# Routing and shared expert of a post-norm MoE layer: scatters ordered by rank of expert, shared output staged through DRAM

## Chip, cores, metric

One core of a Trainium2 chip. The metric is the device time of one execution in microseconds; the kernel before has a median of 1143.25 us over three runs (1142.96 to 1143.93).

## What is computed

```python
x = layernorm(x + attention(x))                 # x: 2 x 1024 tokens, width 512
scores = sigmoid(gate_w @ x) + gate_b           # 16 experts
weights, indices = top_k(scores, 4); weights /= weights.sum(-1)
shared = (silu(x @ w1_shared) * (x @ w3_shared)) @ w2_shared          # hidden width 352
routed = sum over the 4 chosen: weight * (silu((x @ w1[e]) * (x @ w3[e])) @ w2[e])
out = layernorm(x + shared + routed)
```

Attention has one head of width 512 with an added bias from a second, 128-wide attention. All of it is in float32, made of two parts (high and low) and three matmuls per product.

## The kernel before

Every float32 product is three matmuls: high x high, high x low, low x high (`product`, L1185 to L1189). The high part is a rounded copy (ScalarE, or GpSimd for weights), the low part the subtraction (DVE `lo_part`, L831, or GpSimd).

**Attention** runs to about 434 us and leaves 16 tiles of 128 tokens in `acc`. The second batch's eight tiles are normalised on DVE (L1007 to L1013), transposed on TensorE (`second_x1`) and split on ScalarE and DVE.

**Shared expert and router** share TensorE. The 352 hidden channels are three chunks (SHC = 3), the 2048 tokens four quarters (NBLK = 4) of 512, which gives 12 units (`UNITS`, L331): first the four of chunk 0, then two a quarter. `hidden(u)` (L1407) is 24 matmuls of 128x512, the projection with w1 and then with w3; ScalarE applies silu in place of a copy (`shared_silu`), DVE multiplies (`shared_mul`), ScalarE and DVE split the result (`shared_hi`, `shared_lo`) and `down(d)` (L1421) is 12 matmuls into banks 4 to 7. The first chunk has 32 spare columns; 16 of them hold the router's weights, so rows 0 to 15 of its w1 result are the logits. `logits_copy` takes them out, `logits_back` transposes them, `router_scores` applies the sigmoid, and `router_choice(nb)` (L1023, DVE) finds the four experts of each token of a quarter and sorts them by expert number. After all four, `ranks` (L1434) counts with matmuls the place of each token within its expert, and `dispatch` (L1056, DVE) computes `pos`, the row of each (token, choice) in a list sorted by expert in which each expert starts on a multiple of 128 rows, and `tab`, the expert of each block.

**GpSimd** splits the nine pieces of the shared weights, makes the small constants (L498 to L512), splits the eleven pieces of expert 0 (`split_expert(0)`, L514) and then issues 64 scatters (L523), 16 tiles times 4 choices, tile by tile, from `acc` to `sorted_tokens_dram`. Semaphore `sc_st[nb]` counts those of a quarter. Then it splits experts 1 to 15 into a ring of four slots; from expert 4 on it waits for the last block of the expert four before (L533). At the end it gathers 64 times (L548) from `expert_rows_dram`, adding into `acc`: round k takes the k-th choice of all tiles and waits until `y_cp` has reached `last + 3` (L540), which stands for the landing of the last block of expert 12 + k.

**Evacuation.** After each quarter's third `down`, DVE adds the four banks to `acc` (`evacuate`, L1095). As the scatters read `acc`, it waits first for that quarter's 16 scatters, and the next quarter's first `down` waits for it (`acc_ok`, L1426). Its place in DVE's queue is ahead of the next unit's low parts, so those wait too.

**Block loop.** There are 79 blocks of 128 rows (MAXB = 79), some of them empty. ScalarE waits for all scatters (L794), then loads blocks from DRAM (`load_block`, ring of four, up to five ahead), evicts the transposed tokens (`block_x_hi`), the hidden layer and the result (`block_store`, scaled by the routing weight and stored to `expert_rows_dram`, ring of four semaphores). TensorE per block (L1545 to L1558): 12 matmuls of w1, three transposes of the block before, 12 matmuls of w3, four transposes of the block after, 9 matmuls of the block before.

**End.** Pairs of tiles are normalised: statistics on DVE (L1174), square root and scaling on ScalarE (L822, L825), after ScalarE has seen the last result land (L817), then stored.

## Time and profile before

| | |
|---|---|
| median of three runs | 1143.25 us |
| the profiled execution | 1143.66 us, span 1141.9 us |
| TensorE matmul | 1068.3 us busy, 94% of the span |
| TensorE weight load | 933.0 us, 82% |
| DVE | 453.5 us, 40% |
| ScalarE | 383.3 us, 34% |
| GpSimd | 582.0 us, 51% |
| mean granted TensorE clock | 0.974 |

The span runs from the first instruction to the last. Busy shares are means over all stages; matmuls are pipelined, so a busy TensorE need not be at its peak. "Chain" below is the chain of work that ended last, followed back from the last instruction; "issue" in it is time for which the profile shows no wait. L12 is line 12 of the kernel before; many matmuls have one line, L1188, since a helper issues them.

### The profile page before, as it was taken

To read this page: it belongs to the slowest core of one execution; us is meant where nothing else is said; L and a number is where in the kernel's file an instruction comes from. 1 tells how busy PE (TensorE), PEld (TensorE's weight loads), DVE (VectorE), ACT (ScalarE), POOL (GpSimd) and SP (SyncE) were. 2 spreads that over 40 slices of the span, in tenths; PEclk is the share of its full clock that TensorE was granted. 3 is DMA by queue.
4 is the path that set the end of the run, shared out by engine and by line. 5 is a ranking of instruction groups with operands and counts; after the bars stand their busy time and mean duration, and the time that the engine had idled before them with its cause. 6 is when DMAs were issued, how large, how long until landed. Compare 5 with 4: busy or idle time off the path is not lost.

```text
span 1141.9 us, 17395 instructions
## 1 busy us (share of the span) xinstructions
PE 1068.3 (94%) x5689; PEld 933.0 (82%) x5689; DVE 453.5 (40%) x980; ACT 383.3 (34%) x702; POOL 582.0 (51%) x573
## 2 busy tenths in 40 slices
PE   7999999999999999779489999999999999999980
PEld 6888888888888887558389999999999999999970
DVE  5356344436634448932223323322332333322225
ACT  4234222233422235211023333333333333333335
POOL 3120500032030029577899708867388994288854
PEclk9999999999999999989889999999999999999995
DMA  6200375510027993255556535555455664399969
GB/s 204 97 15 1 102 258 184 221 48 10 1 95 260 327 308 88 68 201 202 207 171 178 152 105 155 173 148 170 128 163 162 185 184 123 99 195 220 217 124 252
DMA packets 85601, 177.01 MB, mean 155 GB/s; under 512 B 11921, under 2 KB 39569, under 8 KB 84369
## 3 DMA queue, kind: packets, MB, share of 16 engines
q10 hardware_dynamic: 23584, 83.50, 21.6%
q1 hardware_dynamic: 47600, 58.59, 17.6%
q0 software_dynamic: 14336, 33.82, 12.7%
q8 instruction: 54, 0.88, 0.3%
q14 instruction: 27, 0.21, 0.1%
HBM read 131.83 MB, written 85.78 MB: 191 GB/s over the span
## 4 chain that ended last, share of the span: by engine, by line
PE 71%; POOL 15%; issue 7%; DVE 4%; DMA 2%; ACT 1%; POOLq 0%; SPq 0%; ACTq 0%
PE ps L1188 63%; POOL acc L548 8%; POOL sorted_tokens_dram L523 6%; PE ps L1511 2%; PE ps L1526 2%; PE ps L1354 1%; PE ps L1320 1%; PE ps L1194 1%; DVE R L834 1%; POOL R L478 1%; DMA acc<-expert_rows_dram,pos 1%; DVE acc L882 1%; POOL R L476 1%; DMA acc<-_attn_hidden_states_dram 0%; DVE small L1041 0%
## 5 line engine op out<-in xcount | busy, mean ns | idle before, releaser
L1188 PE MATMUL ps<-R 128*128 (+2 forms) x4683 | 1011.5, 370 | 19.4 <-DVE acc L1101 10.1
L1188 PEld LDWEIGHTS ps<-R 128*128 128x128 f32 (+1 forms) x4683 | 820.5, 190 | 136.0 <-issue 22.3
L834 DVE TENSOR_TENSOR R<-ps,R 128x512 fp32r<-128x512 f32 (+1 forms) x282 | 182.1, 651 | 423.5 <-ACT R L782 259.2
L476 POOL TENSOR_TENSOR R<-raw,ones 128x352 fp32r<-128x352 f32 (+2 forms) x176 | 149.8, 851 | 95.8 <-PE ps L1188 88.3
L478 POOL TENSOR_TENSOR R<-raw,R 128x352 fp32r<-128x352 f32 (+2 forms) x176 | 183.0, 1040 | 13.8
L439 POOL TENSOR_TENSOR R<-raw,ones 128x512 fp32r<-128x512 f32 x27 | 31.5, 1166 | 267.0 <-PE ps L1188 215.7
L548 POOL DMA_INDIRECT acc<-expert_rows_dram,pos x64 | 99.1, 1549 | 19.9 <-issue 18.3
L558 ACT ACTIVATE R<-ps 128x512 fp32r<-128x512 f32 x124 | 70.9, 596 | 99.6 <-PE ps L1354 47.7
L763 ACT ACTIVATE R<-ps 128x512 fp32r<-128x512 f32 x79 | 47.4, 600 | 162.2 <-PE ps L1511 162.2
L790 ACT ACTIVATE scratch<-ps,small 128x512 f32<-128x512 f32 x79 | 54.5, 689 | 99.9 <-PE ps L1188 91.2
L523 POOL DMA_INDIRECT sorted_tokens_dram<-acc,pos x64 | 65.1, 1017 | 32.1 <-issue 19.2
L1145 DVE TENSOR_TENSOR small<-small,ps 128x352 f32<-128x352 f32 x79 | 41.2, 521 | 70.0 <-PE ps L1188 70.0
L772 ACT ACTIVATE small<-ps 128x352 f32<-128x352 f32 x79 | 36.8, 466 | 95.1 <-PE ps L1188 95.1
L1511 PE MATMUL ps<-ident,R 128*128 128x128 f32 x316 | 47.8, 274 | 12.4 <-DMA R<-sorted_tokens_dram 12.4
L858 DVE TENSOR_REDUCE stat<-ps 128x1 f32<-128x1024 f32 x32 | 39.1, 1220 | 40.5 <-PE ps L1188 40.4
L1511 PEld LDWEIGHTS ps<-ident,R 128*128 128x128 f32 x316 | 39.6, 141 | 14.4 <-issue 12.8
L669 ACT ACTIVATE scratch<-ps,stat 128x1024 f32<-128x1024 f32 x16 | 17.9, 1118 | 90.0 <-DVE stat L860 90.0
L836 DVE SCALAR_TENSOR_TENSOR R<-ps,bcol,R 128x512 fp32r<-128x512 f32 x32 | 24.0, 749 | 40.7 <-ACT R L560 40.7
L776 ACT ACTIVATE small<-small 128x352 f32<-128x352 f32 x79 | 38.7, 490 | 2.0 <-DVE small L1145 2.0
L1526 PE MATMUL ps<-ident,small 128*128 128x128 f32 x237 | 38.7, 272 | 0.0
L782 ACT ACTIVATE R<-ps 128x384 fp32r<-128x384 f32 x79 | 38.4, 486 | 0.5 <-ACT scratch L790 0.5
L560 ACT ACTIVATE R<-ps,bcol 128x512 fp32r<-128x512 f32 x32 | 21.9, 686 | 47.6 <-PE ps L1188 47.6
(129 smaller groups left out, 490.5 us busy)
## 6 DMA issues: line engine op xcount, KB each, us to landing
raw<-in_L_ffn_w_routed_dram SPq DMA_DIRECT2D x128, 176.0 KB, 2.5
...
expert_rows_dram<-scratch ACTq DMA_DIRECT2D x79, 256.0 KB, 3.6
raw<-in_L_ffn_w_routed_dram SPq DMA_DIRECT2D x32, 256.0 KB, 2.7
acc<-_attn_hidden_states_dram SPq DMA_DIRECT2D x24, 256.0 KB, 4.4
raw<-in_L_attn_c_attn_w_dram SPq DMA_DIRECT2D x18, 256.0 KB, 6.3
out_dram<-acc SPq DMA_DIRECT2D x16, 256.0 KB, 4.9
```

The source lines that it names most:

```text
L476: nc.gpsimd.tensor_tensor(hi, src, ones[0:rows, :].to_broadcast([rows, width]), ALU.mult).then_inc(fw_hi, 1)
L478: nc.gpsimd.tensor_tensor(lo, src, hi.bitcast(f32), ALU.subtract).then_inc(fw_lo, 1)
L523: nc.gpsimd.indirect_dma_start(out=xs_dram, out_offset=bass.IndirectOffsetOnAxis(ap=at, axis=0), in_=rows[:, t, :], in_offset=None).then_i ...
L548: nc.gpsimd.indirect_dma_start(out=acc[:, t, :], out_offset=None, in_=ys_dram, in_offset=bass.IndirectOffsetOnAxis(ap=pos[:, n:n + 1], axi ...
L558: nc.scalar.activation(dst, src, ACT.Copy).then_inc(done, 1)
L763: nc.scalar.activation(RXT[:, 0], tiled(bank(2)), ACT.Copy).then_inc(xr_hi, 1)
L790: nc.scalar.activation(yring[b % 4], bank(4 + 3 * (b % 2)), ACT.Copy, scale=block_w[:, b:b + 1]).then_inc(y_cp, 1)
L834: nc.vector.tensor_tensor(dst, src, hi.bitcast(f32), ALU.subtract).then_inc(done, 1)
L1145: nc.vector.tensor_tensor(z[b % 2][:, 0:HID], z[b % 2][:, 0:HID], bank(1 + 5 * (b % 2))[:, 0:HID], ALU.mult).then_inc(z_mul, 1)
L1188: ins = nc.tensor.matmul(dst, lhs(a), rhs(b_), start=first and i == 0, stop=last and i == 2)
L1511: ins = nc.tensor.transpose(bank(2)[:, k * P:(k + 1) * P], xrows[b % 4][:, k * P:(k + 1) * P], ident[:, :])
L1526: ins = nc.tensor.transpose(bank(3)[:, c * P:(c + 1) * P], z[b % 2][:, c * P:(c + 1) * P], ident[:, :])
```

## The change

1. The projections with w1 of chunk 0 of all four quarters come before most of those with w3 (`first`, `third`), with banks of their own, so all logits are there sooner; the order of ScalarE's and DVE's work follows. The four router choices stand ahead of all shared products on DVE.
2. Half of the second batch's eight normalisations move from DVE to ScalarE (`norm_odd`).
3. Expert 0's eleven pieces are split on ScalarE and DVE, one or two beside each high and low part (`E0_AT`), no longer on GpSimd.
4. The scatters go rank by rank: all tiles' first choice (lowest expert number), then all second choices, and so on. Block b holds no row of a rank above b, so `load_block(b)` for b below 4 waits for the scatters of ranks up to b only. Load 2 stands ahead of block 0's first eviction, loads 3 to 6 in block 1.
5. `evacuate` copies the banks to five staging buffers (`STAGED`), ScalarE stores them to `shared_rows_dram`, and GpSimd adds them to `acc` with 16 accumulating DMAs after it has split expert 4.
6. The ring of result stores has two semaphores in place of four, so the last gathers wait for `last + 1`.

```diff
+    sh_dram = nc.dram_tensor("shared_rows_dram", (TILES * P, D), f32, kind="Internal").ap()
...
+        SW2[SHC - 1] = view(35840, 2, D)
+        HB = [view(at, 2, BLK) for at in (34816, 24576)]
...
+        lgT = [scratch[0:NE, 2 * BLK:3 * BLK], scratch[0:NE, 3 * BLK:4 * BLK], small[0:NE, 0, :], small[0:NE, 0, :]]
...
+        STAGED = [0, 4, 0, 4, 0, 1, 4, 0, 0, 1, 2, 4, 0, 1, 2, 3]
+
+        def staged(t):
+
+            if STAGED[t] == 4:
+                return small[:, :, 0:D // 2]
+            return scratch[:, D * STAGED[t]:D * (STAGED[t] + 1)].rearrange("p (h n) -> p h n", h=2)
+
+        def stored_through(t):
+
+            return 16 * sum(STAGED[i] == STAGED[t] for i in range(t + 1))
...
+        sc_st = [sem(f"sc_st{k}") for k in range(TOPK)]
...
+        y_st = [sem(f"y_st{s}") for s in range(2)]
+        ev_ok = sem("ev_ok")
+        sh_st = [sem(f"sh_st{s}") for s in range(5)]
...
+        UNIT_BANKS = [(0, 2), (1, 4), (3, 5), (6, 2), (0, 1)] + [((3, 0), (1, 2))[u % 2 == 0] for u in range(5, SHU)]
+
+        H_ORDER = [0, 1, 2, 4, 3] + list(range(5, SHU))
...
+        E0_AT = {1: [0], 2: [1], 3: [2], 4: [3], 5: [4], 6: [5], 7: [6], 8: [7], 9: [8, 9], 10: [10]}
...
-            split_expert(0)
-
             pool.wait_ge(xs_init, 16 * INIT_COPIES)
-            pool.wait_ge(x1_ok, TILES)
-            for nb in range(NBLK):
-                pool.wait_ge(pos_ok, nb + 1)
-                for t in range(nb * TPB, (nb + 1) * TPB):
-                    for k in range(TOPK):
-                        at = pos[:, TOPK * t + k:TOPK * t + k + 1]
-                        nc.gpsimd.indirect_dma_start(out=xs_dram, out_offset=bass.IndirectOffsetOnAxis(ap=at, axis=0),
-                                                     in_=rows[:, t, :], in_offset=None).then_inc(sc_st[nb], 16)
+            pool.wait_ge(x1_ok, TB + TB // 2)
+            pool.wait_ge(x1a_ok, TB // 2)
+            for k in range(TOPK):
+                for t in range(TILES):
+                    if k == 0 and t % TPB == 0:
+                        pool.wait_ge(pos_ok, t // TPB + 1)
+                    at = pos[:, TOPK * t + k:TOPK * t + k + 1]
+                    nc.gpsimd.indirect_dma_start(out=xs_dram, out_offset=bass.IndirectOffsetOnAxis(ap=at, axis=0),
+                                                 in_=rows[:, t, :], in_offset=None).then_inc(sc_st[k], 16)
             pool.wait_ge(tab_ok, 1)
             for e in range(1, NE):
                 if e == 1:
                     pool.wait_ge(h_mm, SHU)
+                    pool.wait_ge(fw_lo, SHP + PIECES)
                 elif e < NWS:
                     pool.wait_ge(o_mm, SHU)
                 else:
                     freed = pool.value_load(tab[0:1, MAXB + 1 + e - NWS:MAXB + 2 + e - NWS], min_val=1, max_val=MAXB + 1)
                     pool.wait_ge(blk_done, freed)
                 split_expert(e)
+                if e == NWS:
+
+                    for s in range(5):
+                        pool.wait_ge(sh_st[s], 16 * STAGED.count(s))
+                    for k in range(TOPK):
+                        pool.wait_ge(sc_st[k], 16 * TILES)
+                    for t in range(TILES):
+                        nc.gpsimd.dma_start(acc[:, t, :], sh_dram[t * P:(t + 1) * P, :], accum_op=ALU.add).then_inc(g_ld[t], 16)
...
                 e = NE - TOPK + k
                 last = pool.value_load(tab[0:1, MAXB + 1 + e:MAXB + 2 + e], min_val=1, max_val=MAXB + 1)
-                pool.wait_ge(y_cp, last + 3)
+                pool.wait_ge(y_cp, last + 1)
                 nc.gpsimd.tensor_tensor(lw[:, 0:1], ones[:, :], ones[:, :], ALU.mult).then_inc(y_in, 1)
                 pool.wait_ge(y_in, k + 1)
-                pool.wait_ge(acc_ok, NBLK)
                 for t in range(TILES):
-                    if k:
...
+                    rows_at = bass.IndirectOffsetOnAxis(ap=pos[:, n:n + 1], axis=0)
+                    pool.wait_ge(g_ld[t], 16 * (k + 1))
+                    nc.gpsimd.indirect_dma_start(out=acc[:, t, :], out_offset=None, in_=ys_dram, in_offset=rows_at,
                                                  compute_op=ALU.add).then_inc(g_ld[t], 16)
...
-                act.wait_ge(h_mm, u + 1)
                 if c:
...
+                    act.wait_ge(a_mm, u + 1)
+                    if nb >= 2:
+                        act.wait_ge(lt_ps, nb - 1)
...
-                if nb:
+                act.wait_ge(a_mm, nb + 1)
+                if nb == 3:
                     act.wait_ge(lt_ps, nb)
-                nc.scalar.activation(lgT, bank(2 * (nb % 2))[0:NE, :], ACT.Copy).then_inc(lg_cp, 1)
+                nc.scalar.activation(lgT[nb], bank(UNIT_BANKS[nb][0])[0:NE, :], ACT.Copy).then_inc(lg_cp, 1)
...
+                for i in E0_AT.get(d, []):
+                    n = SHP + i
+                    (hi, _), rows, width = piece_dst(0, i)
+                    act.wait_ge(wraw_ld[n % 3], 16 * (n // 3 + 1))
+                    nc.scalar.activation(hi, raw[0:rows, n % 3, 0:width], ACT.Copy).then_inc(fw_hi, 1)
+
+            def shared_store(nb):
+
+                for s in range(TPB):
+                    t = nb * TPB + s
+                    act.wait_ge(ev_ok, t + 1)
+                    act.dma_start(sh_dram[t * P:(t + 1) * P, :].rearrange("p (h n) -> p h n", h=2), staged(t)).then_inc(sh_st[STAGED[t]], 16)
...
-                act.wait_ge(lt_ps, nb + 1)
+                act.wait_ge(lt_ps, max(nb, 1) + 1)
...
+            def norm_odd(t):
+                nc.scalar.activation(acc[:, t, :], acc[:, t, :], ACT.Identity, bias=rstd[:, 0, t:t + 1],
+                                     scale=rstd[:, 2, t:t + 1]).then_inc(x1a_ok, 1)
...
-            shared_silu(0)
             logits_copy(0)
-            for t in range(TB):
+            act.wait_ge(nm_ok, BATCH)
+            norm_odd(TB + 1)
+            norm_odd(TB + 3)
+            logits_copy(1)
+            transposed_hi(3 * TB)
+            norm_odd(TB + 5)
+            norm_odd(TB + 7)
+            for t in range(1, TPB):
                 transposed_hi(3 * TB + t)
-            shared_silu(1)
-            logits_copy(1)
             router_scores(0)
             router_scores(1)
-            shared_silu(2)
+            for t in range(TPB, TB):
+                transposed_hi(3 * TB + t)
             logits_copy(2)
             router_scores(2)
+            logits_copy(3)
+            router_scores(3)
+            act.wait_ge(fw_lo, SHP)
+            shared_silu(0)
+            shared_silu(1)
+            shared_silu(2)
             shared_silu(3)
-            logits_copy(3)
             shared_hi(0)
-            router_scores(3)
             shared_silu(4)
             shared_hi(1)
...
             shared_hi(4)
+            shared_store(0)
             shared_silu(7)
...
+            shared_store(1)
             shared_silu(9)
...
+            shared_store(2)
             shared_silu(11)
             shared_hi(11)
...
             def load_block(b):
-                if b >= 4:
+                if b < TOPK:
+                    act.wait_ge(sc_st[b], 16 * TILES)
+                else:
                     act.wait_ge(w_ok, b - 3)
+                    act.wait_ge(xr_ps, b - 3)
                 act.dma_start(xrows[b % 4], xs_dram[b * P:(b + 1) * P, :]).then_inc(xs_ld[b % 4], 16)
...
+                    act.wait_ge(sh_st[4], 16 * STAGED.count(4))
...
 
                 act.wait_ge(blk_done, b + 2)
-                if b >= 4:
-                    act.wait_ge(y_st[b % 4], 16 * (b // 4))
+                if b < 4:
+                    act.wait_ge(sh_st[b], 16 * STAGED.count(b))
+                if b >= 2:
+                    act.wait_ge(y_st[b % 2], 16 * (b // 2))
...
-                act.dma_start(ys_dram[b * P:(b + 1) * P, :], yring[b % 4]).then_inc(y_st[b % 4], 16)
-
-            for nb in range(NBLK):
-                act.wait_ge(sc_st[nb], 16 * TPB * TOPK)
+                act.dma_start(ys_dram[b * P:(b + 1) * P, :], yring[b % 4]).then_inc(y_st[b % 2], 16)
+
             act.wait_ge(tab_ok, 1)
+            load_block(0)
+            load_block(1)
+            shared_store(NBLK - 1)
             act.wait_ge(ys_init, 16 * (TOPK + 1))
-            for b in range(4):
-                load_block(b)
+            load_block(2)
             block_x_hi(0)
-            load_block(4)
...
-                if b + 5 < MAXB:
+                if b == 1:
+                    for n in range(3, 7):
+                        load_block(n)
+                elif 1 < b < MAXB - 5:
                     load_block(b + 5)
                 if b:
                     block_store(b - 1)
-            for b in range(MAXB - 4, MAXB):
-                act.wait_ge(y_st[b % 4], 16 * (b // 4 + 1))
-            nc.scalar.activation(warm[:, :], ones[:, :], ACT.Copy).then_inc(y_cp, 4)
+            for b in range(MAXB - 2, MAXB):
+                act.wait_ge(y_st[b % 2], 16 * (b // 2 + 1))
+            nc.scalar.activation(warm[:, :], ones[:, :], ACT.Copy).then_inc(y_cp, 2)
...
+                if c == 0:
+                    dve.wait_ge(h_mm, H_ORDER.index(u) + 1)
...
-
-            for t in range(3):
-                norm_tile(TB + t, x1_ok)
-            shared_mul(0)
-            for t in range(TB):
-                if t + 3 < TB:
-                    norm_tile(TB + t + 3, x1_ok)
+                for i in E0_AT.get(d, []):
+                    n = SHP + i
+                    (hi, lo), rows, width = piece_dst(0, i)
+                    lo_part(fw_hi, n + 1, lo, raw[0:rows, n % 3, 0:width], hi, fw_lo)
+
+            norm_tile(TB, x1_ok)
+            norm_tile(TB + 2, x1_ok)
+            transposed_lo(3 * TB)
+            norm_tile(TB + 4, x1_ok)
+            norm_tile(TB + 6, x1_ok)
+            for t in range(1, TB):
                 transposed_lo(3 * TB + t)
...
-                ranks = bank(3)[:, 0:TILES * NE].rearrange("p (t e) -> p t e", t=TILES)
...
+                ranks = bank(7)[:, 0:TILES * NE].rearrange("p (t e) -> p t e", t=TILES)
...
+                    if nb == 0:
+                        shared_mul(3)
...
                 dve.wait_ge(o_mm, SHC * (nb + 1))
-                dve.wait_ge(sc_st[nb], 16 * TPB * TOPK)
                 for s in range(TPB):
                     t = nb * TPB + s
-                    last = nc.vector.tensor_tensor(acc[:, t, :], bank(4 + s), acc[:, t, :], ALU.add)
-                last.then_inc(acc_ok, 1)
-
-            shared_mul(1)
+                    if stored_through(t) > 16:
+                        dve.wait_ge(sh_st[STAGED[t]], stored_through(t) - 16)
+                    nc.vector.tensor_copy(staged(t), bank(4 + s).rearrange("p (h n) -> p h n", h=2)).then_inc(ev_ok, 1)
+
             router_choice(0)
-            shared_mul(2)
             router_choice(1)
-            shared_mul(3)
-            shared_lo(0)
             router_choice(2)
             router_choice(3)
+            shared_mul(0)
+            shared_mul(1)
+            shared_mul(2)
+            shared_lo(0)
+            dispatch()
             shared_mul(4)
             shared_lo(1)
-            dispatch()
             shared_mul(5)
             shared_lo(2)
             shared_lo(3)
...
-                    dve.wait_ge(g_ld[t], 16 * TOPK)
+                    dve.wait_ge(g_ld[t], 16 * (TOPK + 1))
...
-                pe.wait_ge(*((lg_sg, nb) if nb else (xt_lo, TB * (BATCH + 2))))
+                pe.wait_ge(*((lg_sg, nb) if nb >= 2 else (xt_lo, TB * (BATCH + 1))))
...
+            def project(u, w, bk, between=None):
+
+                nb, c = UNITS[u]
...
+                        between(k)
+                    ins = product(bank(bk), lambda i: w[c][:, i, k, :], lambda i: x1t(i, k, nb), k == 0, k == KD - 1)
+                return ins
+
+            def first(u, between=None):
+                project(u, SW1, UNIT_BANKS[u][0], between).then_inc(a_mm, 1)
+
+            def third(u, between=None):
+                project(u, SW3, UNIT_BANKS[u][1], between).then_inc(h_mm, 1)
+
...
-                if u >= 2:
+                if u >= 6:
...
-                for n, (w, bk) in enumerate(((SW1, 2 * (u % 2)), (SW3, 2 * (u % 2) + 1))):
-                    for k in range(KD):
-                        if between:
...
+                project(u, SW1, UNIT_BANKS[u][0], between)
+                project(u, SW3, UNIT_BANKS[u][1]).then_inc(h_mm, 1)
...
-                    pe.wait_ge(acc_ok, nb)
+                    pe.wait_ge(ev_ok, TPB * nb)
...
-                pe.wait_ge(h3_ok, 4)
...
-            pe.wait_ge(xt_lo, TB * (BATCH + 1))
-            pe.wait_ge(fw_lo, 2)
-            hidden(0)
-
             def second_x1(t):
 
-                pe.wait_ge(x1_ok, TB + t + 1)
+                pe.wait_ge(*((x1a_ok, t // 2 + 1) if t % 2 else (x1_ok, TB + t // 2 + 1)))
                 pe.wait_ge(xt_lo, xt_free(3 * TB + t))
...
+
+                def step(k):
...
+            pe.wait_ge(xt_lo, TB * (BATCH + 1))
+            pe.wait_ge(fw_lo, 1)
+            first(0)
+            first(1)
+            logits_back(0)
             pe.wait_ge(res_ok, TILES)
-            hidden(1, second_x1)
+            for t in range(TPB):
+                second_x1(t)
+            logits_back(1)
+            pe.wait_ge(fw_lo, 2)
+            third(0)
+            for t in range(TPB, TB):
+                second_x1(t)
             pe.wait_ge(xt_lo, TB * (BATCH + 1) + TPB)
-            hidden(2, back_at(0, 1))
+            first(2)
             pe.wait_ge(xt_lo, TB * (BATCH + 2))
-            hidden(3, back_at(None, 2))
+            first(3, back_at(2))
+            third(1, back_at(3))
+            third(2)
             pe.wait_ge(fw_lo, 5)
-            hidden(4, back_at(None, 3))
-            pe.wait_ge(lg_sg, NBLK)
-            pe.wait_ge(fw_lo, 3)
+            pe.wait_ge(h1_cp, 2)
+            hidden(4, ranks_at(2))
+            pe.wait_ge(h3_ok, 1)
+            third(3)
+            pe.wait_ge(fw_lo, 8)
+            pe.wait_ge(h1_cp, 5)
+            hidden(5)
+            pe.wait_ge(fw_lo, 9)
+            pe.wait_ge(h3_ok, 3)
+            pe.wait_ge(pos_ok, 1)
             down(0)
-            ranks()
-            pe.wait_ge(fw_lo, 8)
-            hidden(5, ranks_read)
-            pe.wait_ge(fw_lo, 6)
             down(1)
             hidden(6)
-            pe.wait_ge(fw_lo, 9)
             down(2)
             hidden(7)
             down(3)
@@ -1540,7 +1637,7 @@
...
-            pe.wait_ge(acc_ok, NBLK)
+            pe.wait_ge(ev_ok, TILES)
```

## Rows read from the trace of the kernel before

**Rows 1.** Page, part 4: chain that ended last, share of each engine.
```profile
PE 71%; POOL 15%; issue 7%; DVE 4%; DMA 2%; ACT 1%; POOLq 0%; SPq 0%; ACTq 0%
```
**Rows 2.** Chain of waits in the block loop: start us, us, what.
```profile
593.19 4.02 PE ps L1188 x21
...
599.89 4.02 PE ps L1188 x21
```
**Rows 3.** TensorE's order of time, 472 to 550 us: start, us, engine, what, idle before.
```profile
472.37 0.39 PE L1439 MATMUL ps<-crow 128*128 128x256 bf16 x1 [5.17 <-DVE crow L1047]
...
474.42 3.56 PE L1188 MATMUL ps<-R 128*128 128x512 f32 x12
479.83 19.32 PE L1188 MATMUL ps<-R 128*128 128x512 f32 x84 [1.85 <-DVE pos L1081]
506.54 39.84 PE L1188 MATMUL ps<-R 128*128 128x512 f32 x168 [7.40 <-DVE acc L1101]
549.04 8.42 PE L1188 MATMUL ps<-R 128*128 128x512 f32 x36 [2.66 <-DVE acc L1101]
```
**Rows 4.** Chain of waits, 480 to 573 us.
```profile
480.69 1.18 POOL sorted_tokens_dram L523
...
566.96 2.81 DMA R<-sorted_tokens_dram
...
571.03 0.61 ACT R L763
...
572.79 6.44 PE ps L1188 x24
```
**Rows 5.** The tail: chain row 1127.67, then order of time, 998 to 1142 us.
```profile
1127.67 8.44 DMA acc<-expert_rows_dram,pos
...
998.63 0.19 POOL L541 TENSOR_TENSOR lw<-ones 128x1 f32<-128x1 f32 x1 [19.52 <-ACT scratch L790]
...
1099.14 0.19 POOL L541 TENSOR_TENSOR lw<-ones 128x1 f32<-128x1 f32 x1 [10.74 <-ACT scratch L790]
...
1117.13 0.20 ACT L822 ACTIVATE rstd<-rstd 128x2 f32<-128x2 f32 x1
...
1119.50 0.20 ACT L822 ACTIVATE rstd<-rstd 128x2 f32<-128x2 f32 x1 [0.22 <-DVE rstd L866]
...
1137.91 1.52 ACT L825 ACTIVATE acc<-acc,rstd 128x512 f32<-128x512 f32 x2 [0.43 <-DVE rstd L873]
```
**Rows 6.** GpSimd and DVE in order of time, 445 to 488 us.
```profile
445.90 0.09 POOL L512 MEMSET GWT<- 128x1 f32 x1
...
448.96 0.61 DVE L1029 TENSOR_TENSOR small<-small,gb 128x64 f32<-128x64 f32 x1 [2.13 <-ACT small L712]
...
454.35 0.50 DVE L1054 TENSOR_SCALAR crow<-crow 128x16 f32<-128x16 f32 x1
...
469.57 0.23 DVE L1029 TENSOR_TENSOR small<-small,gb 128x64 f32<-128x64 f32 x1
...
473.04 0.17 DVE L1054 TENSOR_SCALAR crow<-crow 128x16 f32<-128x16 f32 x1
...
475.24 0.42 DVE L1062 TENSOR_REDUCE bst<-ps 128x16 f32<-128x256 f32 x1
...
487.74 0.09 DVE L1093 MEMSET small<- 128x32 f32 x1
```
**Rows 7.** Page, part 6, stores of block results; one scatter on GpSimd.
```profile
expert_rows_dram<-scratch ACTq DMA_DIRECT2D x79, 256.0 KB, 3.6
...
522.75 1.45 POOL L523 DMA_INDIRECT sorted_tokens_dram<-acc,pos  x1 [0.30 <-issue]
```
**Rows 8.** Windows: stretch, us, busy of PE, PEld, DVE, ACT, POOL, PEclk, DMA share, GB/s.
```profile
573.00:579.00 6.00, 6.00 (x24) 6.00 (x25) 0.00 (x0) 0.46 (x1) 5.76 (x7) 0.59 0.51 149
```
**Rows 9.** GpSimd in order of time: first pieces of experts 4 and 5.
```profile
635.62 0.78 POOL L476 TENSOR_TENSOR R<-raw,ones 128x352 fp32r<-128x352 f32 x1 [5.72 <-PE ps L1188]
...
689.26 0.78 POOL L476 TENSOR_TENSOR R<-raw,ones 128x352 fp32r<-128x352 f32 x1 [31.54 <-PE ps L1188]
```

68 lines of the change are left out of this document (30 added, 38 removed).

## Prediction

> **What bounds the kernel now.** I read the chain of waits first [rows 1]: 71% of it is TensorE, 15% GpSimd, 7% issue. The engine views place the GpSimd parts: one between attention and the loop over the 79 expert blocks, one at the end. In the block loop the chain is TensorE back to back, 6.70 us a block [rows 2]. Between them (434 to 573 us) TensorE has the shared expert: 432 matmuls at 0.230 us (84 in 19.32), with four stalls inside, 5.17, 1.85, 7.40 and 2.66 us [rows 3]. Two wait for the router's chain on DVE; the two at 506.54 and 549.04 wait for an evacuation of PSUM into acc, which may not touch acc before that quarter's scatters have landed. The last 36 matmuls end at 557.46; the loop's first starts at 572.79, since block 0 is loaded only when all 64 scatters have landed [rows 4]. From the first scatter (480.69) to that load (566.96) are 86.3 us, about 1.28 us each. So today **routing sets when the loop starts**. At the end GpSimd gathers 64 times; the last round is released at 1099.14, after 10.7 us of waiting for the last expert's rows to be in DRAM [rows 5].
>
> **Logits first, expert 0's split moved.** A router choice took 5.9 us beside GpSimd's splitting (448.96 to 454.85) and 3.65 us without (469.57 to 473.21) [rows 6]. GpSimd ends its setup at 446.0 [rows 6] and then, expert 0's eleven pieces having gone to ScalarE and DVE, idles until the scatters. DVE's work ahead of the choices shrinks (four of eight normalisations go to ScalarE), so I let them start at 446.0: 4 x 3.65 gives 460.6, with the last mask 0.9 earlier, 459.7. TensorE comes to the ranks sooner: before it had issued 132 matmuls by 467.2 (472.37 less 5.17), now 90, so 467.2 - 42 x 0.230 = 457.5, less 0.8 for the eight transposes, which no longer sit one by one between matmuls: 456.7. **Stall 3.0 us** (was 5.17). Ranks take 2.05 (472.37 to 474.42): 461.8. DVE does three products and one low part at 0.69, to 463.4, and 5.45 us after its first dispatch step comes the first scatter (475.24 to 480.69): **468.8 instead of 480.7**.
>
> DVE then waits for unit 3's second projection inside dispatch: 18 matmuls to 465.9, 12 more to 468.7, its product to 469.5. The rest of dispatch took 8.0 us (479.8 to 487.8) [rows 6]: 477.5. Unit 4's product and its high and low halves (0.7 + 0.65 + 0.7) end at 479.6. TensorE has done unit 5 and the first down product at 477.0: **stall 2.6 us**.
>
> **Shared output through DRAM.** Evacuation becomes a copy to a staging buffer, so neither 7.40 nor 2.66 remains. But quarter 0 uses two buffers for four tiles, and tiles 2 and 3 wait for the stores of 0 and 1. A 256 KB store lands 3.6 us after issue [rows 7]. The landing lies between nothing (four copies of 0.7) and the 8.44 us of the last gather [rows 5] in place of 3.6. I take 3.6, the same kind of transfer beside similar traffic: down product 2 ends at 490.5; the first copy is done at 491.3, ScalarE, busy with a high part and a piece, issues its store by 492.2, it lands at 495.8, and tiles 2 and 3 take 1.4: 497.2. Unit 7 ends at 496.0: **stall 1.2 us** (0 to 6). Quarter 1 waits once, inside the 5.5 us of unit 9: nothing (up to 4.9 at 8.44). Quarters 2 and 3 have enough buffers. By the Trainium skill ("DMA: Bandwidth & Descriptors", Anatomy of one DMA) such a transfer costs about 2.0 us plus bytes / 436 GB/s, an estimate of 2.6 us; this case's 3.6 is longer, and by the page's figure the sum would be 1.0 us lower.
>
> The expert-0 pieces put eleven 0.5 to 0.6 us steps on ScalarE and DVE beside 78 us of matmuls: nothing. Without that cover they would cost 6.5 us. They do slow scatters: one started under a two-input subtraction took 1.45 instead of 0.97 [rows 7], at most 11 x 0.5 = 5.5 us on GpSimd.
>
> **When the loop starts.** 342 matmuls after the ranks are 78.7 us: 461.8 + 78.7 + 2.6 + 1.2 = 544.3. Then the gap. Block 0 needs only rank-0 rows, but ScalarE's queue has ahead of its first eviction the four stores of quarter 3 (DVE copies until 544.3 + 2.8) and load_block(2), which waits for 48 scatters: 468.8 + 48 x 1.28 + 2.7 = 533, or 539 with the slowed ones, both early. Stores and load issue 0.7, then 1.76 from eviction to matmul (571.03 to 572.79) [rows 4]: 5.3 us, **start at 549.6, 23.2 us sooner**. Load_block(3) needs all 64: 468.8 + 86.3 = 555.1, or 561 slowed, plus 2.9 to load; TensorE transposes block 3 some 19.0 us after the loop's start (before, just ahead of 593.19 [rows 2], 20.0 us after 572.79, of which the clock took 1.0 more), at 568.6. Hidden, by 5 to 11 us; without that cover each us late is a us lost.
>
> **Clock.** After the gap of 15 us, with only four transposes in it, the granted clock was 0.59 of full speed for 6 us [rows 8], near the lower of its levels (1.2 and 2.4 GHz): 24 matmuls took 6.44 us [rows 4], where 21 take 4.02 later [rows 2], 4.6 for 24; after 5.17 us of idleness 12 took 3.56 instead of 2.75, 0.8 lost [rows 3]. A gap of 5.3 us should lose 0.8, not 1.8: **1.0 us** (0 to 1.8).
>
> **The loop.** The new wait on xr_ps repeats what an earlier eviction waited for; the store ring of two asks for a landing within 13.4 us. 6.70 us stays. The 16 accumulating loads stand on GpSimd between experts 4 and 5, where it idled 31.54 us [rows 9]: up to 1.9 us each is free, and the accumulating gathers take 1.55 plus 0.30. Beyond that, TensorE needs expert 5 only after experts 2, 3 and 4, on average 12 blocks (64 full ones over 16 experts) or 80 us, less 21 to split it: another 59 us, so nothing is lost up to 5.6 us each, and 16 us for each us above. Expert 1 is needed 8 blocks in (expert 0's last block ends at 635.5 [rows 9]), 54 us; GpSimd starts it at about 555 and takes 21.
>
> **The tail.** Gathers now wait for two blocks fewer (last + 1, not + 3): 13.4 us. Round 0 was released at 998.63 after 19.5 us of idleness (free at 979.1); now it starts at 986.0 on the old time axis. A round takes 16 x (1.55 + 0.30) = 29.6, so round 2 ends by 1076; round 3 is released at 1099.14 - 13.4 = 1085.7, its first gather starts at 1086.4, its last at 1114.2, landing 8.44 later, 1122.7. ScalarE is free for the normalisation only at 1117.13, as before, and needs 8 pairs x 2.37 (1117.13 to 1119.50): 1136.1, then the store. Before, its last pass ended at 1139.43 and the span at 1141.9, 2.5 later [rows 5]. New end 1138.6: **3.3 us** (0 to 3.5). The next wait here is ScalarE's pairs.
>
> **Sum.** 23.2 + 1.0 + 3.3 = 27.5 us. The profiled execution took 1143.66 (span 1141.9, 1.8 around it), 0.4 above the median 1143.25; so 1143.25 - 27.5 = 1115.7, which I round to 1116.
>
> **Rivals.**
> A. The choices stay slow (5.9 each), as ScalarE's or DVE's own waits stretch them. For: three of four were slow. Against: the one beside an idle GpSimd was fast. All of TensorE's wait for ranks grows by 9: 1125.
> B. Stores land late (8.44) while scatters occupy the DMA engines: 4.8 + 4.9 lost, 1126. For: the scatters keep the DMA engines busy, one every 1.28 us. Against: loads landed in 2.8 [rows 4].
> C. The change does not do at the end what it says: the last round is held by DVE and ScalarE pairs or by landing, and nothing comes: 1143.25 - 24.2 = 1119.
> D. **Slower**: scattering by rank. Before, four scatters in a row wrote one tile's rows to spread experts; now 16 in a row write into the few experts of one rank, and if those writes queue, GpSimd's pitch of 1.28 us grows. It stands in load_block(3): 468.8 + 64 x pitch + 5.6 against 568.6. It decides from a pitch of 1.47, and the kernel is slower from about 1.9 (block 3 was transposed at about 592.7, plus 3.3 from the tail). At 2.2 block 3 comes at 615: 1143 + 22 - 3 = 1162. For: single scatters at 1.45 + 0.30. Against: that one stands beside a DVE instruction [rows 7], and 86.3 us over 64 leaves no room for many.
>
> **Chances.** Forecast 0.60 (its own range 1110 to 1121: no stalls but the last, or each cost at its far end), A 0.12, B 0.10, C 0.08, D 0.05; 0.05 for gains I have missed (below 1110). The range takes in A and B and, below, the loss of all stalls but the last (6.8 us): 1108 to 1128. 0.2% is 2.3 us, about what a measurement of this kernel tells from no change. Faster 0.93, same 0.02, slower 0.05.
>
> **What would show it.** First scatter near 469; router choices 3.6 us each; stalls at the ranks, at down product 1 and 3; loop start near 550 with the first 24 matmuls under 6 us; 6.70 per block; the last round of gathers released 13 us sooner against the loop's end, and ScalarE's pairs back to back behind it. I am wrong if TensorE waits for sorted_tokens_dram at block 0 or 3, if the accumulating loads exceed 1.9 us each, or if the loop's pace changes.

## The result and the profile after

The changed kernel takes **1118.76 us** (median of 4 runs, 1117.06 to 1119.71), beside 1143.39 for the kernel before on the same chip: ratio 0.978, 95% interval 0.977 to 0.980, some 25 us faster. Run twice more beside the experiments, it gave 1116.32 and 1116.51 (ratios 0.975, 0.9735 to 0.9773, and 0.977, 0.9755 to 0.9784). The forecast was 1116.0 in a range of 1108 to 1128. The profiled execution took 1118.34 us (span 1116.6); all rows of "after" are from it, and their lines are those of the changed kernel: L1267 is L1188 of before, L1106 is L1029, L859 is L790, L893 and L896 are L822 and L825.

The page's part 4 (chain that ended last, by engine), and three lines of the list of DMA issues (KB each, median us from issue to landing):

```profile
PE 82%; issue 7%; DVE 4%; DMA 3%; POOL 3%; ACT 1%; ACTq 0%; SPq 0%; DVEq 0%; POOLq 0%
...
acc<-shared_rows_dram POOLq DMA_DIRECT2D x16, 256.0 KB, 13.5
...
shared_rows_dram<-scratch ACTq DMA_DIRECT2D x12, 256.0 KB, 3.7
...
shared_rows_dram<-small ACTq DMA_DIRECT2D x4, 256.0 KB, 3.8
```

Against [rows 1], GpSimd went from 15% of the chain to 3%: routing no longer sets when the block loop starts. TensorE in order of time (start, us, engine, line, what, idle time before it and its releaser), to be laid beside [rows 3, 4]:

```profile
459.03 0.28 PE L1525 MATMUL ps<-crow 128*128 128x256 bf16 x1 [2.27 <-DVE crow L1124]
...
460.13 16.82 PE L1267 MATMUL ps<-R 128*128 128x512 f32 x66
479.48 37.40 PE L1267 MATMUL ps<-R 128*128 128x512 f32 x156 [2.53 <-DVE R L905]
518.60 27.50 PE L1267 MATMUL ps<-R 128*128 128x512 f32 x120 [1.72 <-DVE scratch L1181]
545.93 0.60 PE L1608 MATMUL ps<-ident,R 128*128 128x128 f32 x4
551.92 5.91 PE L1267 MATMUL ps<-R 128*128 x24 [5.39 <-DVE R L905]
```

The four stalls of before (5.17, 1.85, 7.40, 2.66) are now three (2.27, 2.53, 1.72). The loop starts at 551.92 instead of 572.79, **20.9 us sooner**, where 23.2 was forecast. GpSimd and DVE before that:

```profile
445.18 0.23 DVE L1106 TENSOR_TENSOR small<-small,gb 128x64 f32<-128x64 f32 x1 [0.66 <-POOL GWT L535]
...
446.96 0.42 DVE L1118 TENSOR_TENSOR small<-acc,GWT 128x256 f32<-128x256 f32 x1
...
448.87 0.22 DVE L1106 TENSOR_TENSOR small<-small,gb 128x64 f32<-128x64 f32 x1
...
467.77 1.17 POOL L545 DMA_INDIRECT sorted_tokens_dram<-acc,pos  x1 [22.70 <-DVE pos L1158]
```

A router choice takes 3.69 us (445.18 to 448.87, and so all four), and the first scatter starts at 467.77, where 468.8 was forecast. The last starts at 551.88: a pitch of 1.33 us. In the loop the chain's steps are still 6.71 apart (564.91 and 571.62), and TensorE waits for sorted tokens at no block. GpSimd's accumulating loads, and its next expert (compare [rows 9]):

```profile
639.98 14.38 POOL L565 DMA_DIRECT2D acc<-shared_rows_dram  x16
...
667.98 0.77 POOL L503 TENSOR_TENSOR R<-raw,ones 128x352 fp32r<-128x352 f32 x1 [13.62 <-PE ps L1267]
```

16 loads in 14.38 us, 0.90 each: idle time of 31.54 us became 14.4 of work and 13.6 of waiting. The tail (compare [rows 5]): last eviction, the wait for its landing, the first pairs, the last pass:

```profile
1064.50 0.19 POOL L572 TENSOR_TENSOR lw<-ones 128x1 f32<-128x1 f32 x1 [11.21 <-ACT scratch L859]
...
1088.26 0.69 ACT L859 ACTIVATE scratch<-ps,small 128x512 f32<-128x512 f32 x1 [3.20 <-PE ps L1267]
...
1093.88 0.20 ACT L888 ACTIVATE warm<-ones 128x1 f32<-128x1 f32 x1 [4.93 <-DMA expert_rows_dram<-scratch]
...
1095.39 0.20 ACT L893 ACTIVATE rstd<-rstd 128x2 f32<-128x2 f32 x1
...
1112.62 1.52 ACT L896 ACTIVATE acc<-acc,rstd 128x512 f32<-128x512 f32 x2 [0.43 <-DVE rstd L944]
```

Eight pairs of 2.37 us stand back to back from 1095.39, as forecast. **Where the 25.3 us of span came from:** 20.9 before the loop; 0.5 in block 0's 24 matmuls (6.44 to 5.91); 1.5 in the last 9 matmuls (3.85 to 2.34), which is the clock's doing and not the change's (both durations come up again in kernels that have the change, below); 2.4 in the tail.

### The profile page after: what moved, and what is told of

The parts are those of the page before. It is cut to its first block, busy times and chain, and to the rows that moved or that the text cites. A ratio compares the mean times of both kernels' runs of the same rounds, so it can differ in the third digit from the quotient of the medians.

```text
span 1116.6 us, 17506 instructions
## 1 busy us (share of the span) xinstructions
PE 1064.9 (95%) x5689; PEld 931.4 (83%) x5689; DVE 451.7 (40%) x987; ACT 384.1 (34%) x713; POOL 574.1 (51%) x567
## 4 chain that ended last, share of the span: by engine, by line
PE 82%; issue 7%; DVE 4%; DMA 3%; POOL 3%; ACT 1%; ACTq 0%; SPq 0%; DVEq 0%; POOLq 0%
PE ps L1267 74%; PE ps L1608 3%; PE ps L1623 2%; DMA raw<-in_L_ffn_w_shared_dram 1%; PE ps L1399 1%; POOL acc L489 1%; POOL R L468 1%; DVE bst L1253 1%; POOL R L466 1%; DMA acc<-_attn_hidden_states_dram 1%; PE ps L1273 1%; PE ps L1433 1%; DMA expert_rows_dram<-scratch 0%; DVE R L905 0%; DVE scratch L1181 0%
## 5 line engine op out<-in xcount | busy, mean ns | idle before, releaser
L1267 PE MATMUL ps<-R 128*128 (+2 forms) x4683 | 1008.1, 369 | 15.1 <-DVE R L905 13.4
L1267 PEld LDWEIGHTS ps<-R 128*128 128x128 f32 (+1 forms) x4683 | 819.5, 189 | 132.4 <-issue 18.9
L505 POOL TENSOR_TENSOR R<-raw,R 128x352 fp32r<-128x352 f32 (+2 forms) x165 | 171.3, 1038 | 12.9
L503 POOL TENSOR_TENSOR R<-raw,ones 128x352 fp32r<-128x352 f32 (+2 forms) x165 | 139.6, 846 | 73.7 <-PE ps L1267 62.7
L859 ACT ACTIVATE scratch<-ps,small 128x512 f32<-128x512 f32 x79 | 54.5, 689 | 100.7 <-PE ps L1267 78.7
## 6 DMA issues: line engine op xcount, KB each, us to landing
acc<-shared_rows_dram POOLq DMA_DIRECT2D x16, 256.0 KB, 13.5
```

The costliest lines, as they stand in the source:

```text
L503: nc.gpsimd.tensor_tensor(hi, src, ones[0:rows, :].to_broadcast([rows, width]), ALU.mult).then_inc(fw_hi, 1)
L505: nc.gpsimd.tensor_tensor(lo, src, hi.bitcast(f32), ALU.subtract).then_inc(fw_lo, 1)
L859: nc.scalar.activation(yring[b % 4], bank(4 + 3 * (b % 2)), ACT.Copy, scale=block_w[:, b:b + 1]).then_inc(y_cp, 1)
L1267: ins = nc.tensor.matmul(dst, lhs(a), rhs(b_), start=first and i == 0, stop=last and i == 2)
```

## The experiments

Each is an edit of the changed kernel. Differences are to the changed kernel; since its own medians lie between 1116.3 and 1118.8, one of under 2 us is read from the traces or not at all. Experiments 1 to 4 were timed beside the kernel before (1144.19 us there) and not beside the changed one, so their differences reach across comparisons and are given as ranges.

**1. The tail undone.**

```diff
-                pool.wait_ge(y_cp, last + 1)
+                pool.wait_ge(y_cp, last + 3)
```
with `y_st` a ring of four again.

> Undoes the tail's part alone: the ring of store semaphores is four again, and a round of gathers waits for last + 3 stores. My theory (the tail gave 2.5 to 3.3 us): ScalarE's normalisation pairs bound the end of the changed kernel, and with last + 3 the last round is released about 13.4 us later, at about 1078 on its axis, its last gather starts 28 later and lands 8 to 10 us after that, so the last pair waits for the landing again: 1118.8 + 2.5 to 3.3 = 1121.3 to 1122.1. Rival C (the last round is held by something else, the tail gave nothing): 1118.8, and the idle time ahead of ScalarE's pairs unchanged.

Measured: 1123.49 (ratio to before 0.982, 0.981 to 0.984), 5 to 7 us slower and above the 1121.3 to 1122.1 expected; span 1120.5. The last round of gathers is released at 1077.28 instead of 1064.50, 12.8 later. ScalarE:

```profile
1087.60 0.69 ACT L859 ACTIVATE scratch<-ps,small 128x512 f32<-128x512 f32 x1 [3.19 <-PE ps L1267]
...
1092.14 0.20 ACT L888 ACTIVATE warm<-ones 128x1 f32<-128x1 f32 x1 [3.86 <-DMA expert_rows_dram<-scratch]
...
1111.54 0.20 ACT L893 ACTIVATE rstd<-rstd 128x2 f32<-128x2 f32 x1 [2.21 <-DVE rstd L937]
...
1116.51 1.52 ACT L896 ACTIVATE acc<-acc,rstd 128x512 f32<-128x512 f32 x2 [0.43 <-DVE rstd L944]
```

From the last eviction to the last pass's end are 30.4 us here (1087.60 to 1118.03) and 25.9 in the changed kernel (1088.26 to 1114.14): the tail's part is worth **4.5 us**, more than forecast. The idle times of 2.2 ahead of the last pairs are DVE waiting for gathers to land; in the changed kernel they are 0.22. Rival C is refuted.

**2. Block 0 waits for every scatter.**

```diff
+                if b == 0:
+                    for k in range(TOPK):
+                        act.wait_ge(sc_st[k], 16 * TILES)
```
in `load_block`.

> Block 0's load waits for all 64 scatters instead of those of rank 0; all else as changed. My theory (rank order pays because block 0 needs only the first 16): the last scatter starts at 551.9 and lands about 2.7 later, then load 2.8, transpose and eviction 1.8: the loop starts at about 559 to 560 instead of 551.9, the first 24 matmuls take about 6.4 instead of 5.9: 1118.8 + 7.5 to 8.5 = 1126 to 1127.5. Rival (the loop's start is set by ScalarE's queue and the loop catches up, or block 3's wait held it anyway): under 1121.

Measured: 1129.82 (ratio 0.988, 0.986 to 0.989), 11 to 13.5 us slower, over the 1126 to 1127.5 expected. TensorE:

```profile
518.27 27.45 PE L1270 MATMUL ps<-R 128*128 128x512 f32 x120 [1.77 <-DVE scratch L1184]
558.00 1.09 PE L1611 MATMUL ps<-ident,R 128*128 128x128 f32 x4 [12.28 <-DMA R<-sorted_tokens_dram]
561.31 6.88 PE L1270 MATMUL ps<-R 128*128 x24 [2.22 <-DVE R L908]
```

The loop starts 9.4 us later, 1 to 2 more than expected (0.5 of it in the transposes, 1.09 instead of 0.60 behind 12.28 us of idleness), and the 24 matmuls lose another 1.0. These rows hold 10.4 us. Block 1's first 12 matmuls took 3.57 instead of 2.18, 1.4 more. Together that is the 11.8 us by which the two profiled spans differ (1128.4 and 1116.6), so all of it reaches the end; the rival is refuted.

**3. Rank order and DRAM staging undone together.** Scatters by tile, the evacuation adds into acc after its quarter's scatters, no stores, no accumulating loads (the logits' order, expert 0's pieces and the tail stay):

```diff
-            for k in range(TOPK):
-                for t in range(TILES):
+            for t in range(TILES):
+                for k in range(TOPK):
...
-                    nc.vector.tensor_copy(staged(t), bank(4 + s).rearrange("p (h n) -> p h n", h=2)).then_inc(ev_ok, 1)
+                    nc.vector.tensor_tensor(acc[:, t, :], bank(4 + s), acc[:, t, :], ALU.add).then_inc(ev_ok, 1)
```

> Undoes the scatters by rank and the shared output through DRAM together (tile-major scatters, the evacuation adds into acc once that quarter's scatters have landed, the loads wait for all scatters, no stores and no accumulating loads); logits first, expert 0's pieces on ScalarE and DVE, and the tail stay. My theory: scatters end at about 467.8 + 64 x 1.31 = 551.6, load and eviction as before, so the loop starts at 559 to 560, and the evacuations still wait for scatters: quarter 0's 16 have landed at about 492, in time for down product 3; quarter 2's 48 at 533, quarter 3's at 554, where TensorE's wait ends in the same gap. 1126 to 1128, of which the router and the tail have 15 to 17 of the 24.6 us and the two parts undone 7 to 9. Rival (DRAM staging is the larger part, as the two stalls of 7.40 and 2.66 come back in full): 1132 or more.

Measured: 1128.88 (ratio 0.987, 0.986 to 0.989), 10 to 12.5 us slower, a little above the expected range's top. TensorE:

```profile
479.69 56.30 PE L1258 MATMUL ps<-R 128*128 128x512 f32 x240 [2.53 <-DVE R L897]
538.03 10.04 PE L1258 MATMUL ps<-R 128*128 128x512 f32 x36 [2.04 <-DVE acc L1172]
558.49 1.08 PE L1599 MATMUL ps<-ident,R 128*128 128x128 f32 x4 [10.43 <-DMA R<-sorted_tokens_dram]
561.38 6.04 PE L1258 MATMUL ps<-R 128*128 x24 [1.80 <-DVE R L897]
```

The 7.40 of [rows 3] does not come back, since the scatters now start 11 us sooner (469.59 instead of 480.69); of the evacuations only quarter 2's waits (2.04). The loop starts at 561.38, as in experiment 2. So in this kernel staging through DRAM is worth nothing by itself: with it and all scatters awaited the loop starts at 561.31, without it at 561.38. What the two parts give together, 10 of the 25 us, is that block 0 can start on a quarter of the scatters. Tile-major scatters have the same pitch (469.59 to 552.28, 1.31): rival D is refuted.

**4. Expert 0 split by GpSimd again.**

```diff
-        E0_AT = {1: [0], 2: [1], 3: [2], 4: [3], 5: [4], 6: [5], 7: [6], 8: [7], 9: [8, 9], 10: [10]}
+        E0_AT = {}
...
+            pool.wait_ge(fo_mm, TILES)
+            split_expert(0)
             pool.wait_ge(xs_init, 16 * INIT_COPIES)
```

> Expert 0's eleven pieces are split by GpSimd again, after its setup and ahead of the scatters; ScalarE and DVE are rid of them. My theory (a router choice beside GpSimd's splitting takes 5.9 us, beside an idle GpSimd 3.7): GpSimd splits from about 446 to 467 or later, all four choices take 5 to 5.9 each, the ranks come at about 467, TensorE's wait for them grows from 2.3 to 9 or 10, the first scatter starts at 476 to 477, and the time is 1118.8 + 7 to 9 = 1126 to 1128; less up to 3 us that the stalls further on and the clock return. Rival (the choices were fast for another reason, such as ScalarE's share of the normalisations): choices stay at 3.7, first scatter at 467.8 unless GpSimd is still splitting, 1118 to 1120.

Measured: 1126.19 (ratio 0.985, 0.983 to 0.986), 7 to 10 us slower; the profiled execution was the slowest of four (1129.46). DVE in a choice, and GpSimd beside it; the first scatter; TensorE's last 276 matmuls of the shared expert:

```profile
446.89 0.72 DVE L1108 TENSOR_TENSOR small<-small,gb 128x64 f32<-128x64 f32 x1 [0.87 <-POOL GWT L535]
...
449.41 1.15 DVE L1120 TENSOR_TENSOR small<-acc,GWT 128x256 f32<-128x256 f32 x1
...
453.01 0.23 DVE L1108 TENSOR_TENSOR small<-small,gb 128x64 f32<-128x64 f32 x1
...
449.35 0.94 POOL L505 TENSOR_TENSOR R<-raw,R 128x352 fp32r<-128x352 f32 x1
...
478.14 1.17 POOL L547 DMA_INDIRECT sorted_tokens_dram<-acc,pos  x1 [9.62 <-DVE pos L1160]
...
490.31 65.06 PE L1269 MATMUL ps<-R 128*128 128x512 f32 x276 [2.53 <-DVE R L907]
```

The four choices start 6.0 us apart (446.89 to 464.85 for the fourth). The same product of two SBUF tiles takes 0.42 us beside an idle GpSimd and 1.15 here, where it starts 0.06 after a GpSimd subtraction and outlasts it by 0.27. The Trainium skill ("SBUF — State Buffer", SBUF: two separate sides) says that such a DVE instruction and a GpSimd one share a port pair that the first to start holds to its end; this row agrees. TensorE waits 11.2 us for the ranks instead of 2.27, the first scatter starts 10.4 later, the loop 8.7 later (560.63). Moving those eleven pieces is thus the other large part. With the logits' new order kept and the pieces back on GpSimd, the first scatter is only 2.6 us sooner than in the kernel before (478.14 instead of 480.69). No run undoes the logits' order or the four moved normalisations alone, so what they give beside the pieces is not shown. The last row speaks of its price: 276 matmuls without a stall, where the changed kernel has one of 1.72 ahead of down product 6.

**5. The gap before the loop.** ScalarE evicts block 0's tokens before it issues quarter 3's stores and the third load; DVE makes block 0's low part before it evacuates quarter 3; TensorE's wait for that stands behind block 0's W3.

```diff
             load_block(1)
+            block_x_hi(0)
             shared_store(NBLK - 1)
             act.wait_ge(ys_init, 16 * (TOPK + 1))
             load_block(2)
-            block_x_hi(0)
...
-            evacuate(3)
...
             block_x_lo(0)
+            evacuate(3)
...
-            pe.wait_ge(ev_ok, TILES)
...
+                if b == 0:
+                    pe.wait_ge(ev_ok, TILES)
```

> The changed kernel again, beside the three edits of it below: 1118 to 1120, ratio 0.978 to before; loop start 551.9, stalls 2.3, 2.5 and 1.7, gap 5.8.

> Only the gap ahead of the block loop is edited: ScalarE evicts block 0's tokens before it issues quarter 3's stores and the third load, DVE makes block 0's low part before it evacuates quarter 3, and TensorE waits for the evacuation only ahead of block 0's down product. Theory (the 5.8 us are ScalarE's and DVE's queues, not data): eviction at about 0.6 after TensorE's four transposes, so the gap shrinks from 5.8 to about 2.4, the loop starts 3.4 sooner, the next 24 matmuls lose about 0.5 less to the clock: 3.4 to 4.4 us less than the changed kernel, 1114 to 1115.5. Rival (block 3's scatters are the next wait right behind, as GpSimd's last scatter starts at 551.9 and block 3 is now wanted at 567.5): a new wait of TensorE or ScalarE for sorted tokens at block 3, gain under 2.

Measured in one comparison: the changed kernel 1116.32, this 1112.88 (ratio 0.9725, 0.9705 to 0.9745): **3.4 us less**. TensorE and ScalarE:

```profile
546.45 5.57 PE L1267 MATMUL ps<-R 128*128 x24 [1.83 <-DVE R L905]
551.86 0.60 PE L1608 MATMUL ps<-ident,R 128*128 128x128 f32 x4
...
544.66 0.60 ACT L830 ACTIVATE R<-ps 128x512 fp32r<-128x512 f32 x1 [5.53 <-PE ps L1608]
546.61 2.74 ACTq L756 DMA_DIRECT2D shared_rows_dram<-scratch  x4
```

The gap was queues, not data. Against the changed kernel of the same comparison (gap 6.1, start 550.49), the loop starts 4.0 sooner, and there is no wait at block 3.

**6. The order of DVE's work.** (a) unit 3's product moves from the first to the third dispatch step, (b) quarter 1's evacuation goes ahead of unit 7's low part; then both, each alone, and both with experiment 5.

```diff
-                    if nb == 0:
+                    if nb == 2:
                         shared_mul(3)
...
-            shared_lo(7)
             evacuate(1)
+            shared_lo(7)
```

> Only the order of DVE's work in the shared expert is edited: unit 3's product moves from the first to the third of the dispatch steps, where TensorE has finished it, and quarter 1's evacuation goes ahead of unit 7's low part. Theory: the stall of 2.53 ahead of down product 1 falls to about 0.5, as DVE no longer waits 2.07 inside dispatch; that of 1.72 ahead of down product 6 vanishes or halves; and the granted clock, 0.83 for 10 us behind the first of them, stays at 1.00, worth 1.7: 3.7 to 5.5 us less than the changed kernel. Rival (the clock falls there for another reason, the bounds are elsewhere): the stalls shrink but 480 to 490 stays at 0.83, and the gain is 2 to 3.8. Second rival: the first scatter comes 2 us sooner and GpSimd's pitch or DVE's later products move the stall only, gain under 1.

> The changed kernel a third time, beside the halves of the edit of DVE's order: 1115 to 1119. The stalls come out as in its other executions (2.3 to 2.6, 2.53, 1.7); what the clock takes behind them differs from one execution to the next by up to 1.6 us each, if that part is chance.

> Only unit 3's product is moved within dispatch. Theory from the runs so far: the stall ahead of down product 1 is 2.53 at any clock because DVE and TensorE both start from the end of unit 3's second projection; with the product moved, DVE's own chain sets it, and it is 2.1 (0.4 us gained), no more, plus or minus what the clock takes. The stall of 1.7 ahead of down product 6 stays. 0 to 1 us less than the changed kernel.

> Only quarter 1's evacuation goes ahead of unit 7's low part. Theory: the stall of 1.7 ahead of down product 6 vanishes and nothing takes its place, 1.7 us less than the changed kernel; the stall ahead of down product 1 stays 2.53. Rival (the low part of unit 7, now later, holds down product 7, or the loop's start is set by something else): 0.5 or less.

> Both edits together. If they are independent, the sum of the two gains, 7 to 10 us: 1109 to 1112. If block 3's scatters become the next wait, it shows here first, as the loop starts about 7 us sooner while GpSimd's scatters do not: block 3 wanted at about 562 to 564, its rows loaded at about 553 (last scatter 549.8 if the first comes 2 us sooner) + 2.7 + 2.9 = 555.4, so no wait is expected; a wait would mean that the scatters bind from here on.

Measured, with stalls ahead of down products 1 and 6 and the loop's start from the traces:

```
                    us        ratio to before          stalls      loop start
changed, first      1118.76   0.978 (0.977 to 0.980)   2.53 1.72   551.92
changed, second     1116.32   0.975 (0.9735 to 0.9773) 2.53 1.69   550.49
changed, third      1116.51   0.977 (0.9755 to 0.9784) 2.53 1.64   550.13
(a) and (b)         1115.44   0.975 (0.973 to 0.977)   2.13 0      547.20
(a) alone           1116.11   0.976 (0.974 to 0.978)   2.14 1.89   551.99
(b) alone           1116.56   0.976 (0.975 to 0.978)   2.53 0      547.97
(a), (b) and 5      1109.69   0.969 (0.967 to 0.971)   2.14 0      543.59
```

(b)'s stall vanished, as each theory said. (a)'s went from 2.53 to 2.13 or 2.14, as the later expectation had it, and not to the 0.5 of the first one. What they were worth at the end did not come out: (a) and (b) together gave 0.9 where 3.7 to 5.5 were expected. (b) takes its stall away and starts the loop 2 to 4 us sooner, yet its time is that of the changed kernel within the intervals; (a) takes 0.4 us off one stall, and 1.07 stand at down product 3 instead (none or 0.4 in the changed kernel): it moved. With the gap closed, both give 3.2 more than experiment 5 alone, 6.6 below the changed kernel of the same comparison, where 7 to 10 were expected. So (b)'s 1.7 us are shown in the rows; that they reach the end is shown only together with (a) and experiment 5.

Why the stall at down product 1 is 2.53 at any clock: in the changed kernel DVE waits inside dispatch for unit 3's second projection,

```profile
468.92 0.69 DVE L1075 TENSOR_TENSOR scratch<-scratch,ps 128x512 f32<-128x512 f32 x1 [2.07 <-PE ps L1267]
```

and in the second execution, with the clock at full speed, only 0.47 for the same product (at 466.70). Both engines start from the end of that projection, so their difference stays the same.

**What the clock does** bears on the rest. The granted clock in windows (stretch, us, busy of PE, PEld, DVE, ACT, POOL, PEclk, DMA share, GB/s), changed kernel, first execution (a value under 1.00 has both of its levels, 1.2 and 2.4 GHz, in it):

```profile
459.00:462.00 3.00, 2.97 (x22) 2.55 (x23) 2.89 (x10) 0.63 (x1) 0.00 (x0) 0.73 0.02 5
462.00:470.00 8.00, 8.00 (x33) 6.52 (x33) 5.59 (x14) 0.60 (x1) 1.92 (x2) 0.89 0.06 24
479.48:495.48 16.00, 16.00 (x63) 13.05 (x64) 5.37 (x9) 4.25 (x8) 12.34 (x13) 0.89 0.73 253
```

third execution, and in the last line (a) and (b):

```profile
459.00:462.00 3.00, 3.00 (x23) 2.56 (x21) 2.93 (x7) 0.63 (x1) 0.00 (x0) 1.00 0.02 5
462.00:470.00 8.00, 8.00 (x37) 6.63 (x36) 7.05 (x17) 0.60 (x1) 2.44 (x3) 1.00 0.09 35
477.05:493.05 16.00, 16.00 (x63) 13.10 (x64) 5.30 (x9) 4.25 (x8) 12.35 (x13) 0.89 0.73 253
...
477.73:493.73 16.00, 16.00 (x70) 13.24 (x71) 5.99 (x10) 4.26 (x8) 12.35 (x13) 1.00 0.77 264
```

The same 66 matmuls behind the ranks took 16.82 us in the first execution, behind a wait of 2.27 us, and 15.21 in the second and third, behind 1.59. The wait's length is not what decides: in experiment 1 they took 15.26 behind 2.29, in experiment 3 15.21 behind 2.90. The windows of 16 us start where the stall ahead of down product 1 ends. Behind 2.53 us their mean clock was 0.89 in all nine executions that had this stall, and TensorE did 63 matmuls in them instead of 70, a loss of about 1.6 us; behind 2.13 or 2.14 it was 1.00 in two executions and 0.89 in the third. The 24 matmuls of block 0 took 5.4 to 6.7 behind gaps of 5 to 6.5 us, 5.57 in experiment 5 behind 2.6, and 4.13 with both edits behind 2.2. The 12 matmuls that follow in block 1 took 3.72 in the changed kernel's second execution and 2.18 and 2.19 in the other two. The last 9 matmuls of the kernel took 3.85 before, 2.34 after and 3.91 in (b) alone, each behind 2.2 us of idleness:

```profile
1082.11 3.91 PE L1267 MATMUL ps<-R 128*128 x9 [2.17 <-DVE R L905]
```

From the loop's start to the last eviction (b) alone therefore took 538.1 us and the changed kernel 536.3, 538.6 and 535.4 in its first, second and third profiled execution. In (b)'s profiled execution this took back what the earlier start had given: against the third execution it starts the loop 2.2 sooner and evicts its last block 0.5 later. For the executions without a trace it is not shown. The medians of repeats of one kernel differ by 2.4 us, more than the 1.7 looked for.

## Why the prediction was right, and where it was not

**What bounds, and the sign.** Routing set the loop's start, and freeing it gave most of the gain: 20.9 of 25.3 us.

**Choices and ranks.** Start 446.0 forecast, 445.18 measured; 3.65 each, 3.69; stall 3.0, 2.27; first scatter 468.8, 467.77. The pitch of the scatters was read too short, 1.28: before, 64 of them start between 480.69 and 563.99, 1.32 apart, and after 1.33; no wait came near enough for it to matter. Experiment 4 shows the reason given, GpSimd's splitting, to be the cause (rival A's price, 9, came out as 7 to 10).

**Down product 1.** 2.6 forecast, 2.53.

**Quarter 0's staging.** A stall of 1.2 was forecast at down product 3; there was none (0.38 in the second execution). The store is issued at 493.06 and its tile is free at 496.10, 3.0 later, not 3.6.

**Quarter 1's staging was the step that failed.** It was costed at nothing, "inside the 5.5 us of unit 9"; the stall is 1.72. DVE's rows, and the issues of two DMA queues:

```profile
512.20 0.69 DVE L905 TENSOR_TENSOR R<-scratch,R 128x512 fp32r<-128x512 f32 x1 [2.12 <-ACT R L744]
512.81 0.52 DVE L905 TENSOR_TENSOR R<-raw,R 128x352 fp32r<-128x352 f32 x1
513.25 1.28 DVE L1181 COPY scratch<-ps 128x512 f32<-128x512 f32 x2
513.36 0.33 SPq L445 DMA_DIRECT2D raw<-in_L_ffn_w_routed_dram  x1
513.97 0.92 ACTq L756 DMA_DIRECT2D shared_rows_dram<-scratch  x2
514.45 0.68 DVE L1181 COPY small<-ps 128x512 f32<-128x512 f32 x1
517.76 0.69 DVE L1181 COPY scratch<-ps 128x512 f32<-128x512 f32 x1 [2.64 <-DMA shared_rows_dram<-scratch]
```

What stands ahead of the first copy on DVE was left out: unit 7's low part, which itself waits for ScalarE's high part, and an expert-0 piece behind it. ScalarE's high part starts with the down product's end (511.54), the copies 1.7 us later, and the store of the tile that shares its buffer lands 3.8 after issue. With the evacuation first (experiment 6, b) the stall is gone, and without the pieces (experiment 4) too. So expert 0's pieces, forecast at nothing, have a part in it, and in two ways. By its place on DVE the piece puts off the copies by 0.43 us (1.71 behind the start of ScalarE's high part here, 1.28 in experiment 4). And it frees a buffer of raw weights, so that SyncE issues a load of 256 KB for it 0.6 us ahead of the store (513.36 and 513.97). In all seven executions with the load in that place the store landed 3.7 to 4.0 us after issue. In the four where it stands behind the store or is not there (experiment 4, b alone, a and b, and all three edits) it took 2.2 to 2.7. That the load delays the store is read from these rows; no edit moves the load alone. The Trainium skill ("DMA: Bandwidth & Descriptors", Anatomy of one DMA) would give an estimate of 2.6, by a fit made on transfers that GpSimd issues, while ScalarE issues these; the four agree with it, the seven do not, and the measurement decides, as in [rows 7].

**Matmul time of the shared expert.** 342 matmuls were taken at 0.230, 78.7 us; they took 81.7 without the stalls (460.13 to 546.10, less 4.25), 80.2 in the third execution. The clock behind short stalls was costed at nothing, though [rows 3] had a sign of it (12 matmuls in 3.56 behind 5.17 us). About 1.5 of it comes every time, behind down product 1's stall, and 1.5 came by chance.

**Gap and clock.** Gap 5.3 forecast, 5.8 measured; in the same place, ScalarE's queue, and experiment 5 shows it. The clock after it was to give back 1.0 us; 0.5 came.

**The tail.** 3.3 forecast; 2.4 in the profiles, 4.5 by experiment 1. Two rows tell why. Before, the last 9 matmuls ran slowly, and the wait for gathers, which does not hang on them, hid 1.5 of that; so the profiles show less than experiment 1, where both kernels ran them in 2.3. And after, ScalarE waited 4.93 for the last block's landing instead of 3.89 before (its pairs began at 1117.13 [rows 5]), which is about the 0.9 by which the forecast was too high.

**Sum.** The loop's start was 2.3 short: 3.0 by the matmuls' clock, 1.7 by quarter 1, 0.5 by the gap, less 1.2 at quarter 0, 0.7 as the ranks began sooner and 1.0 as they took 1.1 us (459.03 to 460.13) instead of 2.05. With the clock 0.5 and the tail 0.9 short, and 1.5 won by the chance of the last matmuls: 27.5 - 3.7 + 1.5 = 25.3. The forecast's total was within 3 us by terms that partly cancel. Rivals B, C and D did not happen; the loop's pace, the accumulating loads (0.90 us each against a limit of 1.9) and block 3's cover held.
